# One-hots of the row permutations: from VectorE to ScalarE in a two-layer graph kernel

## The edit

The one-hot is made on ScalarE. Four activations write |count - rank|, one for each of the four tiles, with the rank as the bias of each partition and a scale of -1. After a drain one activation over all 512 columns writes relu(1 - |count - rank|), which is 1 where the two integers agree and 0 elsewhere. VectorE made it with one comparison for equality over 512 columns. In a round ScalarE makes the first one-hot before all else, and the second one after it has copied the turned rows of layer 0 out. In the prologue ScalarE casts the next adjacency tile ahead of the one-hots and copies, in place of after the copies. The wait of the "out" kind on an earlier copy is gone, since ScalarE itself makes that copy; a wait for the rank is new.

```diff
+            def pick_rows(x):                      # ScalarE
+                kind, k = PERMS[x]
+                need(act, permuted, x - 1)
+                g, part = k // GROUP, k % GROUP
+                if kind == "in":
+                    act.wait_ge(place_put, g + 1)
+                    mine = rank[:, GROUP * g:GROUP * (g + 1)]
+                elif g < GROUP:
+                    act.wait_ge(own_ld, 16)
+                    ...
+                else:
+                    mine = own_in[:, GROUP * g:GROUP * (g + 1)]
+                there = pick[x % 2]
+                for t in range(GROUP):
+                    act.activation(there[:, P * t:P * (t + 1)], count[:, P * part:P * (part + 1)], ACT.Abs,
+                                   bias=mine[:, t:t + 1], scale=-1.0)
+                act.drain()
+                act.activation(there[:, :], there[:, :], ACT.Relu, bias=ones[:, 0:1], scale=-1.0)\
+                    .then_inc(pick_ready, 1)
...
             for n in range(AHEAD):                 # ScalarE, prologue
                 if n % GROUP == GROUP - 1:
                     totals(n // GROUP)
+                cast(n + 2)
+                for x in PERMS_OF_STEP[n]:
+                    pick_rows(x)
                 for x in PERMS_OF_STEP[n]:
                     copy_perm(x)
-                cast(n + 2)
             for r in range(ROUNDS - 1):
                 j = r - LATER
                 perms = list(PERMS_OF[r])
+                if perms:
+                    pick_rows(perms[0])
                 if first(j - 2):
...
                 if first(r - 1):
                     turn(r - 1)
+                if perms[1:]:
+                    pick_rows(perms[1])
...
-            def pick_rows(x):                      # VectorE
...
-                v.tensor_tensor(there, mine.unsqueeze(2).broadcast_to([P, GROUP, P]),
-                                count[:, P * part:P * (part + 1)].unsqueeze(1).broadcast_to([P, GROUP, P]),
-                                ALU.is_equal).then_inc(pick_ready, 1)
...
                     rank_rows(ranked_in(r - 1))
-                for x in PERMS_OF[r]:
-                    pick_rows(x)
                 settle()
...
-                for x in PERMS_OF_STEP[n]:
-                    pick_rows(x)
```

More of the change, by code:

```diff
@@ L795, in copy_perm @@
                     act.activation(turned_out[k % 2][:, :], perm_p[:, 0:C], ACT.Copy).then_inc(perm_copied, 1)
+            def pick_rows(x):
[7 more added lines that the diff above has]
+                    act.wait_ge(own_ld, 16)
+                    own = own_first[:, :].rearrange("p (k c) -> p k c", c=SENT - OWN)[:, :, 0]
+                    mine = own[:, GROUP * g:GROUP * (g + 1)]
+                else:
[7 more added lines that the diff above has]
+                    .then_inc(pick_ready, 1)
             def turn(i):
@@ L1210, in rank_rows @@
                                     ALU.mult, ALU.add).then_inc(rank_put, 1)
-            def pick_rows(x):
[L1214 to L1228, removed]
-                v.tensor_tensor(there, mine.unsqueeze(2).broadcast_to([P, GROUP, P]),
-                                count[:, P * part:P * (part + 1)].unsqueeze(1).broadcast_to([P, GROUP, P]),
-                                ALU.is_equal).then_inc(pick_ready, 1)
             def index_rows(b, part):
```

## The program it belongs to

```python
# layer 0: max over up to 25 neighbours, then a linear map
vals, idx = top_k(where(A != 0, -arange(N), -inf), 25)
feats = where(valid[..., None], x[idx], -inf)
agg = feats.max(axis=2)
agg = where((degree <= 25)[..., None], maximum(agg, 0.0), agg)
x = layernorm(x + relu(concat([x, agg], -1) @ W0 + b0))

# layer 1: attention over all neighbours, 8 heads of 32
Wh = x @ W1
e = leaky_relu(s1[:, :, None, :] + s2[:, None, :, :] + edge_emb[edge_types])
alpha = softmax(where((adj == 0)[..., None], -1e9, e), axis=2)
h = einsum('bijh,bjhd->bihd', alpha, Wh)
x = layernorm(x + elu(layernorm(h) * gamma + beta))
```

## Where the time went without the edit

| What | Value |
|---|---|
| time, median of 3 | 3093.79 us (3092.72 to 3096.11) |
| the profiled execution, its own time | 3092.66 us |
| span of its trace | 3091.0 us |
| GpSimd (POOL) busy | 2248.6 us, 73% |
| VectorE (DVE) busy | 2527.6 us, 82% |
| TensorE (PE) busy | 2013.8 us, 65% |
| ScalarE (ACT) busy | 1059.0 us, 34% |
| granted TensorE clock, mean | 0.817 of full speed |

### Its profile

One profiled execution on the slowest core, in us unless ns is written; L12 is line 12 of the kernel. 1 busy time (PEld: TensorE's weight loads), 2 busy tenths in 40 slices (PEclk: granted clock), 3 DMA queues, 4 the chain that ended last, 5 costly groups with the idle time before them and its releaser, 6 DMA issues.

```text
span 3091.0 us, 30467 instructions
## 1 busy us (share of the span) xinstructions
PE 2013.8 (65%) x6994; PEld 1427.5 (46%) x6995; DVE 2527.6 (82%) x5840; ACT 1059.0 (34%) x2587; POOL 2248.6 (73%) x2341
## 2 busy tenths in 40 slices
PE   8257566656666667767767677666676556477565
PEld 1134344534454455545545455444455444366453
DVE  6798887898888989799879988789896866577676
ACT  4223233333334334334343334333432222234334
POOL 3475667777777777777777777777777777777774
PEclk9968788877787888878878888888888887689787
DMA  8877676666666666666666666676655554445443
GB/s 303 260 227 226 198 218 208 192 182 188 202 194 198 181 199 212 190 205 196 203 208 193 184 214 201 189 218 186 194 154 146 150 144 133 127 130 170 128 131 93
DMA packets 282490, 577.75 MB, mean 187 GB/s; under 512 B 68801, under 2 KB 192706, under 8 KB 265922
## 3 DMA queue, kind: packets, MB, share of 16 engines
q0 software_dynamic: 109824, 305.79, 35.2%
q1 hardware_dynamic: 172482, 269.96, 26.4%
HBM read 488.78 MB, written 86.77 MB: 186 GB/s over the span
## 4 chain that ended last, share of the span: by engine, by line
POOL 50%; issue 19%; DVE 10%; PE 5%; DVEq 2%; DMA 2%; ACT 1%; POOLq 0%; ACTq 0%; SPq 0%
POOL ring L705 49%; DVEq L1125 2%; DVE agg L1352 2%; DVE pay L1171 1%; PE att_p L1015 1%; PE lin_p L978 1%; DVE ring L1491 1%; PE score_p L951 1%; DMA ring<-table_d,top 1%; POOL pair_s L713 1%; DMA ring<-table_d,idx 0%; DVE pick L1229 0%; DVE lst L1250 0%; DMA ring<-nat_d,idx 0%; PE score_p L956 0%
## 5 line engine op out<-in xcount | busy, mean ns | idle before, releaser
L705 POOL DMA_INDIRECT ring<-nat_d,idx x1096 | 1078.1, 984 | 390.0 <-issue 355.5
L705 POOL DMA_INDIRECT ring<-table_d,idx x1096 | 1056.9, 964 | 343.2 <-issue 330.9
L1015 PE MATMUL att_p<-ring,ident 128*128 128x256 f32 (+1 forms) x2384 | 571.7, 396 | 212.8 <-ACT x_t L808 128.4
L1015 PEld LDWEIGHTS att_p<-ring,ident 128*128 128x128 f32 (+1 forms) x2384 | 460.1, 197 | 327.1 <-issue 183.3
L1352 DVE TENSOR_REDUCE agg<-ring 128x256 f32<-128x2560 f32 (+9 forms) x120 | 473.2, 3943 | 2.3
L978 PE MATMUL lin_p<-w_s,h_t 128*128 128x256 f32 x1024 | 424.3, 586 | 0.0
L978 PEld LDWEIGHTS lin_p<-w_s,h_t 128*128 128x128 f32 x1024 | 287.0, 294 | 125.0 <-issue 68.1
L836 ACT ACTIVATE neg<-z 128x256 f32<-128x256 f32 x128 | 53.3, 416 | 810.6 <-DVE z L1394 810.5
L1491 DVE TENSOR_TENSOR ring<-ring,score_p 128x1536 f32<-128x1536 f32 (+10 forms) x128 | 320.6, 2505 | 10.8 <-issue 1.6
L965 PE MATMUL turn_p<-ident,xs 128*128 128x128 f32 x256 | 67.2, 355 | 401.8 <-ACT h_t L801 383.7
L951 PE MATMUL score_p<-pay,pick 128*128 128x323 f32 x896 | 298.1, 480 | 18.4 <-DVE pick L1229 15.9
(11 more groups left out here) (192 smaller groups left out, 2886.7 us busy)
## 6 DMA issues: line engine op xcount, KB each, us to landing
adj_i<-in_adj_dram SPq DMA_DIRECT2D x128, 1024.0 KB, 6.0
sorted_d<-srt SPq DMA_DIRECT2D x112, 161.5 KB, 2.3
ring<-nat_d,idx POOLq DMA_INDIRECT x1096, 2.9
ring<-table_d,idx POOLq DMA_INDIRECT x1096, 2.9
table_d<-tab SPq DMA_DIRECT2D x128, 132.0 KB, 3.8
nat_d<-pay SPq DMA_DIRECT2D x32, 514.0 KB, 4.5
pay<-in_x_dram SPq DMA_DIRECT2D x32, 512.0 KB, 7.8
xs<-sorted_d SPq DMA_DIRECT2D x128, 128.0 KB
```

Of the source, the lines that this page charges most:

```text
L705: pool.indirect_dma_start(out=to[:, k * width:(k + 1) * width], out_offset=None, in_=source, in_offset=bass.IndirectOffsetOnAxis(ap=idx_at ...
L1015: last = pe.matmul(att_p[:, 0:C], ident[0:on, :], r3[0:on, s, 0:C], start=(s == 0), stop=(s == k - 1))
```

## On the chip

The edit cost 1.6% of the run time.

The changed kernel takes 3144.68 us (median of 8, 3136.60 to 3154.13) against 3094.94 us for the kernel before (median of 8, 3089.58 to 3099.49). The ratio is 1.0161 with a 95% interval of 1.0146 to 1.0176: slower by 1.6%. The time forecast was 3057 us, in a range of 3015 to 3105 us.

The account below looks back on a forecast made before the run. GpSimd was taken to bound the kernel from about 400 us on, VectorE before. From 3094 us, 35 us of freed gathers and 10 us early came off and 8 us of longer loop was added: 3057 us, range 3015 to 3105 us.

Parts of the forecast that it names:

- GpSimd bounds the middle: From about 400 us on GpSimd's successive gathers bound the kernel; GpSimd with issue makes up 69% of the chain of waits.
- the comparison holds up its gathers: Gathers begun during VectorE's comparisons run long; of 59 us too long, 45 us put down to comparisons, 35 us on the path.
- 10 us come back early, where VectorE bounds: First 400 us: about 26 one-hots of 0.64 us leave VectorE, 17 us, of which 10 us counted as gain.
- the loop of ScalarE and TensorE costs 8 us: Ring short of rows and last 8 rounds with permutations: loop longer by 1 to 2 us a round, 8 us lost.
- The cost of a one-hot: On ScalarE: four activations of 128 columns, a drain and one of 512 columns, estimated at 1.5 to 2.0 us.
- the bound named for one: Each ScalarE activation of 128 columns in a one-hot was put below 0.29 us, since they overlap.
- The strongest way to the other side: ScalarE and TensorE's loop becomes the bound over some 70 rounds, about 3143 us; slower by over 0.2% got 0.18.

## Looking back

### Why the prediction was wrong

**The main cause.** The change is slower by 1.6% because of the last rounds that have permutations: 16 rounds, 13 of them after the last tile of layer 0. There ScalarE's one-hots, 2.0 us each, stand at places in its fixed order where TensorE waits for them: one just before the copy that frees the attention sum, the other between the two permutations. The tail, from the first layer-1 gather of graph 6 on (2692 us in the kernel before), grew from 398.6 to 449.9 us. Over the whole kernel 25.5 us lost before 1244 us, 22.9 us gained from there to 2692 us and 51.3 us lost in the tail make up the 53.9 us between the two traces. With only the 26 one-hots of those 13 rounds given back to VectorE the tail took 397.9 us and the kernel 3092.26 us, a ratio of 1.0000 to the kernel before. With every one-hot still on ScalarE, but made while it waits for TensorE, the tail took 398.2 us and the kernel 3080.94 us, 0.37% faster than before. So what costs the tail is the place in the order, not ScalarE's load.

**That GpSimd bounds the middle, and the comparison holds up its gathers: right.** The mean gathers of the two layers fell from 984 and 964 ns to 958 and 952 ns, and GpSimd's busy time by 43.6 us, where 45 us were forecast. In the kernel before, the 118 gathers that began within a comparison took 40.7 us longer in all than at 0.947 us each. Of GpSimd's 43.6 us, 23 us showed on the path between 1244 and 2692 us; 35 us had been counted. The cause was tested: on top of the kernel with those 26 one-hots back on VectorE, spare comparisons with two SBUF operands on VectorE brought the middle back from 1421.0 to 1446.8 us, and spare reductions of the same length did not (1425.9 us). The Trainium skill, "GPSIMD Engine Reference", Key points, says that GpSimd shares its SBUF interfaces with VectorE and contends with instructions that have two SBUF inputs. By that rule the comparison would hold up a gather and the reduction would not; the traces agree in the main, with 1.91 against 0.95 us, though only 56 of the 91 gathers begun within a spare comparison took more than 1.1 us (none of 99 within a reduction).

**That 10 us come back early, where VectorE bounds: wrong.** The stretch up to 1244 us lost 25.5 us. The step that failed is that VectorE's time for some 26 one-hots in the first 400 us (the trace has 22) was counted as gain, and that nothing was counted for where ScalarE would make them. A one-hot of the kind "in" needs the rank that VectorE has just computed, and ScalarE, having it first in its round, stood 116.8 us for the rank before 1270 us, with the copies behind it held. The square roots stood behind the second one-hot, and VectorE, which had waited 4.1 us for them up to there, now waited 55.3 us. (Both waits go on later, to 200.4 and 113.0 us in all.) With the "in" one-hots alone on VectorE the stretch took 1244.7 us, as before. Moving the first one-hot of a round behind the elu of layer 1 gave back only 11.5 us; how the rest is shared between the later ranks and the later square roots was not separated.

**That the loop of ScalarE and TensorE costs 8 us: the mechanism was right and the size was wrong by a factor of six.** The loop is the alternation in which TensorE sums and permutes and ScalarE copies the results out, each waiting for the other. This is the step that turned the forecast: a loss of 8 us was counted, and the tail alone lost 51.3 us. The prediction named the copy ahead of the attention sum and "the last 8 rounds with permutations", at 1 to 2 us a round. Measured were 5.0 us a round over seven of them (15.3 against 10.3), and 18.0 us in the stretch with the eight permuting rounds before them, which had been left out. Two terms were missed. Both one-hots lie in the loop, not only the first, which makes 4 us a round. And TensorE's clock fell: over the seven rounds about as many matmuls (222, and 220 before) took 70.6 us in place of 52.3, at a granted clock of 0.76 against 0.98. An estimate from these figures is 4.0 + 18.3/7 = 6.6 us a round, more than the 5.0 us measured, since before TensorE had spare time in each round (3.17 and 1.96 us of waiting for VectorE ahead of two sums). No run changed the clock by itself, so the share of each of the two terms is not shown.

**The cost of a one-hot: nearly right.** Four activations of 128 columns took 1.26 us together and the one of 512 columns 0.72 us, 2.0 us in all, the upper end of the 1.5 to 2.0 us forecast. One activation of 128 columns took 0.40 us, but since they overlap each further one added 0.29 us, the bound named for one. The Trainium skill, "ScalarE: Activation LUTs", What ACT_TABLE_LOAD costs, gives about 280 ns + 0.833 ns a column for an activation whose bias is a pointer; an estimate by that page is 387 ns for 128 columns and 707 ns for 512, and the trace agrees with 393 to 403 and 722 ns.

**The strongest way to the other side** gave 3143 us, next to the measured 3145 us, but by luck: it spread the loop's growth over some 70 rounds of the middle, and the middle in fact gained 22.9 us.

### What to carry to other kernels

When work moves to an engine with idle time, ask where in its fixed order its idle time lies, and put the new work there: the same instructions gave 1.6% slower or 0.4% faster here by their order alone. Judge each phase by itself, above all the last one: here GpSimd hid the longer loop of ScalarE and TensorE in the middle, and no longer in the tail. A large total of waits is not a cost by itself: with the last 26 one-hots back on VectorE, TensorE still waited 449.8 us for ScalarE's copies, and the kernel was as fast as before. Before pricing a VectorE instruction by its own duration, look at the GpSimd transfers that begin inside it.

### What the runs showed of the hardware

- Comparisons on VectorE with two SBUF operands, 1.27 us for a pair, held up most gathers that began inside them: in the kernel before, gathers begun at 1563.59 and 1885.40 us took 1.61 and 2.07 us and both ended some 0.8 us after the pair. Not every one was held up: of 118 gathers begun inside a comparison 71 took more than 1.1 us, and one begun 0.01 us after the start of a pair, at 3012.36 us, took 0.95 us. Reductions of the same length with one operand held up none of 99 (0.95 us). The multiplication of the ring by the weights, with one operand in PSUM, did not either: none of the 165 gathers that lay wholly inside one took more than 1.1 us (at 1511.01 us it ran for 2.29 us, and the gather begun at 1511.40 us took 0.95 us).
- TensorE's granted clock differed with the order of ScalarE's work (1.00 is 2.4 GHz, 0.5 is 1.2 GHz). In the same seven rounds it was 0.98 before, 0.76 in the changed kernel, 0.85 with the first one-hot of a round moved (a window of 89 us) and 1.00 with both moved. Between 0.98 and 0.76 TensorE's busy time in these rounds grew by 18.3 us, 2.6 us a round.
